# Pooling stage of a vision block: channel rows in the attend banks, Gram product and turn of two parts in one product

**Trace summary.** The page is one execution under the profiler, slowest core; times in us unless marked ns, Lnnn a source line. Parts: engine busy times, 40 slices in busy tenths (PEclk is TensorE's granted clock), DMA queues, the critical chain, the costliest instruction groups (busy, mean ns, idle before and its releaser), DMA issues. The chain is left out here.

```text
span 1627.9 us, 28157 instructions
## 1 busy us (share of the span) xinstructions
PE 1163.7 (71%) x7941; PEld 949.3 (58%) x7941; DVE 1178.1 (72%) x2668; ACT 776.4 (48%) x2097; POOL 650.1 (40%) x690
## 2 busy tenths in 40 slices
PE   0303243345789999999999998599999999999500
PEld 0203132133468777777777776488888888888400
DVE  5685988898667888888888986377656556556385
ACT  1433323433046555655556554366666666666300
POOL 6000000000023276766767667265676544444300
PEclk9999999999999999999999999799999999999855
DMA  9999999996000111111111111466777666666398
GB/s 379 426 428 377 399 411 402 386 426 213 1 1 12 42 66 36 39 39 38 39 36 41 37 38 46 115 194 193 235 222 225 188 181 184 187 177 183 120 343 326
DMA packets 150892, 302.46 MB, mean 186 GB/s; under 512 B 53105, under 2 KB 117027, under 8 KB 140067
## 3 DMA queue, kind: packets, MB, share of 16 engines
q1 hardware_dynamic: 100012, 244.46, 42.1%
q0 software_dynamic: 23280, 42.66, 7.9%
q10 hardware_dynamic: 27527, 14.48, 3.0%
HBM read 242.30 MB, written 58.88 MB: 185 GB/s over the span
## 5 line engine op out<-in xcount | busy, mean ns | idle before, releaser
L1824 POOL DMA_INDIRECT y_d<-work x224 | 217.4, 971 | 229.9 <-ACT work L1668 174.6
L1026 DVE TENSOR_REDUCE h<-h 128x14 f32<-128x3584 f32 x63 | 244.5, 3881 | 74.1 <-DMA h<-in_x_dram 74.1
L471 POOL DMA_INDIRECT slots_d<-h,work x256 | 249.9, 976 | 68.5 <-issue 65.3
L1636 PE MATMUL p_qt<-us,work 128*128 128x192 f32 x1344 | 231.8, 329 | 14.3 <-issue 14.3
L1636 PEld LDWEIGHTS p_qt<-us,work 128*128 128x128 f32 x1344 | 216.9, 190 | 27.8 <-issue 27.8
L846 ACT ACTIVATE h<-h 128x256 f32<-128x256 f32 x294 | 117.5, 401 | 229.1 <-DMA h<-in_x_dram 121.3
L778 POOL TENSOR_TENSOR work<-work 98x528 f32<-98x528 f32 x128 | 136.5, 1067 | 165.1 <-DVE s L1180 95.2
L1741 DVE TENSOR_TENSOR xtr<-p_kd,xtr 128x512 fp32r<-128x512 f32 x112 | 71.7, 682 | 141.0 <-ACT xtr L1685 141.0
L1459 PE MATMUL p_qt<-kuw,work 128*98 128x104 f32 x1536 | 149.2, 254 | 0.5 <-DVE kuw L1190 0.5
L1459 PEld LDWEIGHTS p_qt<-kuw,work 128*98 128x98 f32 x1536 | 148.3, 167 | 1.1 <-DVE kuw L1190 0.6
L1675 ACT ACTIVATE work<-p_qk,work 128x512 f32<-128x512 f32 x56 | 38.6, 689 | 158.8 <-PE p_qk L1627 158.7
(11 more groups left out here) (282 smaller groups left out, 2810.8 us busy)
## 6 DMA issues: line engine op xcount, KB each, us to landing
h<-in_x_dram SPq DMA_DIRECT2D x84, 1792.0 KB, 13.1
work<-slots_d SPq DMA_DIRECT2D x56, 400.0 KB, 3.7
work<-y_d SPq DMA_DIRECT2D x64, 294.0 KB
us<-in_L_ffn_W_dram SPq DMA_DIRECT2D x56, 288.0 KB
us<-in_L_ffn_W_dram SPq DMA_DIRECT2D x56, 192.0 KB
us<-in_L_ffn_W_dram SPq DMA_DIRECT2D x112, 96.0 KB
out_dram<-h ACTq DMA_DIRECT2D x32, 294.0 KB
work<-in_L_ffn_b_dram SPq DMA_DIRECT2D x56, 96.0 KB
```

The costliest lines, as they stand in the source:

```text
L471: pool.indirect_dma_start(out=slots_d[:, :], out_offset=bass.IndirectOffsetOnAxis(ap=hbi[:, k, n:n + 1], axis=0), in_=h2v[:, n, :], in_off ...
L1026: dve.tensor_reduce(strips[:, r % RING, s, :], xt[:, s, :].rearrange("p (k j l) -> p j k l", k=PATCH, l=PATCH), AX.XY, ALU.add).then_inc(p ...
L1636: mm = pe.matmul(p_qt[:, q // 2, D * (q % 2):D * (q % 2) + D], hid[:, m, 128 * q:128 * q + 128], w2t[:, s, m, :], start=(m == 0), stop=(m ...
L1824: pool.indirect_dma_start(out=y_d[:, :], out_offset=bass.IndirectOffsetOnAxis(ap=ydst[:, s, q:q + 1], axis=0), in_=ys[:, s, q, :], in_offs ...
```

**Old kernel.**

| what | value |
|---|---|
| time, median of 3 runs | 1626.58 us (1626.46 to 1626.89) |
| the profiled execution: time, span | 1629.69 us, 1627.9 us |
| mean granted TensorE clock | 0.963 |
| busy share PE / DVE / ACT / POOL | 71% / 72% / 48% / 40% |

**Task.**

```python
# x: 64 images, 12 channels, 224 x 224; patches of 16 x 16, so 14 x 14 = 196 tokens an image
pooled = x.reshape(64, 12, 14, 16, 14, 16).sum(axis=(3, 5))
h = einsum('bcij,ce->bije', pooled, channel_weights).reshape(64, 196, 192)
a = layernorm(h)                                   # its statistics follow from the 12 pooled channels
q, k, v = split_heads(a @ W_qkv)                   # 12 heads of 16
k1 = exp(k @ proj.T - |k|^2 / 2 - max(k @ proj.T)) # max over ALL keys of all images
q1 = exp(q @ proj.T - |q|^2 / 2 - rowmax)
h = h + normalised(q1 @ (k1.T @ v)) @ W_proj + b_proj
h = h + top2_of_8_experts(layernorm(h))            # gelu MLPs, hidden 384
```

**Patch.** Three things. (1) The channel rows are written to `p_qt`, a bank pair that before only the attend stage used, instead of `p_kd`; in the pooling rounds they no longer wait for the key-max tiles, and the four groups of part four and of part five are issued one by one between key-max products. (2) For parts four and five, the Gram product and the turn of a token tile are one product with a 24-column matrix, the Gram matrix beside the identity; part four's goes to `p_qk`, part five's to `p_m`. Part five's turns no longer wait for part four's normalisation to have read its banks; five of them are issued at once after two key-max tiles. (3) The second normalisation comes after key tile 90 instead of 91. `gram` moves to another place of on-chip memory and its identity half is filled by POOL.

```diff
@@ -86,7 +86,8 @@
 RING = 5
 PARTS_B = ((0, 16), (16, 32), (32, 48), (48, 56), (56, 64))
 NPARTS = len(PARTS_B)
-EASE = 8
+TURN0 = 5
+TILES4 = 2 * (PARTS_B[4][1] - PARTS_B[4][0])
 LN = 19
 ROOT = 1597463007.0
 XSL = 4
@@ -145,7 +146,6 @@
         vmask = sb("vmask", [NPART, 6])
 
         wvp = sb("wvp", [128, 2, GC])
-        gram = sb("gram", [C, C])
         w72 = sb("w72", [128, WC + HM], BF16)
 
         uu, end = carve(0, HT, [NT, K6], BF16)
@@ -175,6 +175,7 @@
         km, end = carve(end, KCH, [T // KCH], of=h2)
         cwg, end = carve(end, C + 1, [GC], of=h2)
         ind3, end = carve(end, 128, [HM], BF16, of=h2)
+        gram, end = carve(end, C, [2 * C], of=h2)
         assert end <= NT * GC
 
         kmx = sb("kmx", [128, 3])
@@ -273,6 +274,7 @@
         dup = sem("dup")
         us_ps = sem("us_ps")
         us_cp = sem("us_cp")
+        eye_set = sem("eye_set")
         km_ps = sem("km_ps")
         km_cp = sem("km_cp")
         km_fin = sem("km_fin")
@@ -724,7 +726,7 @@
                 pool.wait_ge(blank, 8)
                 pool.memset(ats[96:128, :, :, :], 1.0).then_inc(blank, 1)
                 pool.wait_ge(blank, 9)
-
+                pool.tensor_copy(gram[:, C:2 * C], ident[0:C, 0:C]).then_inc(eye_set, 1)
 
                 pool.iota(tab[:, 0:NE], pattern=[[-1, NE]], base=NE, channel_multiplier=0).then_inc(tables, 1)
                 pool.iota(tab[:, NE:2 * NE], pattern=[[REG, NE]], base=0, channel_multiplier=0).then_inc(tables, 1)
@@ -868,7 +870,7 @@
                 act.wait_ge(setup_p, 2)
                 act.copy(wall[:, 0:2 * D], p_kd[0:C, 0, 0:2 * D]).then_inc(setup_a, 1)
                 act.copy(w12t[:, :, :], p_qd[0:NPART, 0, 0:6 * C].rearrange("p (c n) -> p c n", c=6)).then_inc(setup_a, 1)
-                act.mul(gram[:, :], p_qd[0:C, 1, 0:C], 1.0 / D).then_inc(setup_a, 1)
+                act.mul(gram[:, 0:C], p_qd[0:C, 1, 0:C], 1.0 / D).then_inc(setup_a, 1)
                 act.copy(cwg[:, D:GC], p_qk[0:C + 1, 0:NE]).then_inc(setup_a, 1)
                 for g in range(2):
                     act.copy(wproj_s[:, g, D:GC], p_qk[0:NPART, 16 + 16 * g:16 + 16 * g + NE]).then_inc(setup_a, 1)
@@ -905,7 +907,7 @@
                     t0, t1 = tokens_of(p)
                     for n in range(t0 // GG, t1 // GG):
                         act.wait_ge(us_ps, n + 1)
-                        act.copy(us[0:KS, n * GG * HT:(n + 1) * GG * HT], p_kd[0:KS, n % 2, 0:GG * HT])\
+                        act.copy(us[0:KS, n * GG * HT:(n + 1) * GG * HT], p_qt[0:KS, n % 2, 0:GG * HT])\
                            .then_inc(us_cp, 1)
 
                 for r in range(5, ROUNDS):
@@ -1077,11 +1079,16 @@
                     t0, t1 = tokens_of(p)
                     n = t1 - t0
                     t = slice(t0, t1)
+                    if p < NPARTS - 2:
+                        rows = p_m[0:HT, 0:n * C].rearrange("p (t c) -> p t c", t=n)
+                        gram_rows = p_qk[0:HT, 0:n * C].rearrange("p (t c) -> p t c", t=n)
+                    else:
+                        both = (p_qk, p_m)[p - (NPARTS - 2)][0:HT, 0:2 * n * C].rearrange("p (t c) -> p t c", t=n)
+                        gram_rows, rows = both[:, :, 0:C], both[:, :, C:2 * C]
                     dve.wait_ge(pt_ps, p + 1)
-                    dve.tensor_copy(pt[:, t, :], p_m[0:HT, 0:n * C].rearrange("p (t c) -> p t c", t=n)).then_inc(ln1, 1)
+                    dve.tensor_copy(pt[:, t, :], rows).then_inc(ln1, 1)
                     dve.wait_ge(ln1, o + 1)
-                    dve.tensor_tensor(gp[:, t, :], p_qk[0:HT, 0:n * C].rearrange("p (t c) -> p t c", t=n), pt[:, t, :],
-                                      ALU.mult).then_inc(ln1, 1)
+                    dve.tensor_tensor(gp[:, t, :], gram_rows, pt[:, t, :], ALU.mult).then_inc(ln1, 1)
                     dve.wait_ge(ln1, o + 2)
                     dve.tensor_reduce(var1[:, 4, t], gp[:, t, :], AX.X, ALU.add).then_inc(ln1, 1)
                     dve.wait_ge(ln1, o + 3)
@@ -1132,9 +1139,11 @@
                         normalise(NORM_AT.index(r))
                 normalise(NPARTS - 2)
                 n0 = TOK * PARTS_B[NPARTS - 2][0] // KCH
-                key_max(max_span(2, MAX_AT[2][-1])[1], n0 + EASE)
+                left = max_span(2, MAX_AT[2][-1])[1]
+                turns = TURN0 + n0 - left - 2 - (2 * (PARTS_B[3][1] - PARTS_B[3][0]) // GG)
+                key_max(left, n0 + TILES4 - turns)
                 normalise(NPARTS - 1)
-                key_max(n0 + EASE, T // KCH)
+                key_max(n0 + TILES4 - turns, T // KCH)
                 dve.wait_ge(km_cp, T // KCH)
                 dve.tensor_reduce(kmx[0:KCH, 0:1], km[:, :], AX.X, ALU.max).then_inc(km_fin, 1)
 
@@ -1309,32 +1318,45 @@
                     if first == 0:
                         if p == NPARTS - 1:
                             pe.wait_ge(pc_last, 16)
-                            pe.wait_ge(ln1, LN * (p - 1) + 2)
                         else:
                             pe.wait_ge(pc_in, 16 * p + 16)
-                    for t in range(first, last):
-                        pe.matmul(p_qk[0:HT, C * t:C * t + C], pcr[:, at + HT * t:at + HT * t + HT], gram[:, :],
-                                  start=True, stop=True)
-                    for t in range(first, last):
-                        mm = pe.transpose(p_m[0:HT, C * t:C * t + C], pcr[:, at + HT * t:at + HT * t + HT], ident[0:C, 0:C])
+                    if p < NPARTS - 2:
+                        for t in range(first, last):
+                            pe.matmul(p_qk[0:HT, C * t:C * t + C], pcr[:, at + HT * t:at + HT * t + HT], gram[:, 0:C],
+                                      start=True, stop=True)
+                        for t in range(first, last):
+                            mm = pe.transpose(p_m[0:HT, C * t:C * t + C], pcr[:, at + HT * t:at + HT * t + HT],
+                                              ident[0:C, 0:C])
+                    else:
+                        dst = (p_qk, p_m)[p - (NPARTS - 2)]
+                        for t in range(first, last):
+                            mm = pe.matmul(dst[0:HT, 2 * C * t:2 * C * t + 2 * C],
+                                           pcr[:, at + HT * t:at + HT * t + HT], gram[:, :], start=True, stop=True)
                     if last == t1 - t0:
                         mm.then_inc(pt_ps, 1)
 
+                def channel_group(p, i):
+
+                    t0, t1 = tokens_of(p)
+                    g = t0 // GG + i
+                    if i == 0:
+                        pe.wait_ge(ln1, LN * p + LN)
+                        pe.wait_ge(dup, 3 * p + 3)
+                    if g > 1:
+                        pe.wait_ge(us_cp, g - 1)
+                    for t in range(GG):
+                        pe.matmul(p_qt[0:SH0, g % 2, HT * t:HT * t + HT],
+                                  uu[:, GG * g + t, 0:SH0], identb[0:HT, 0:HT], start=True, stop=True)
+                        mm = pe.matmul(p_qt[SH0:KS, g % 2, HT * t:HT * t + HT],
+                                       uu[:, GG * g + t, K6 - KS + SH0:K6], identb[0:HT, 0:HT],
+                                       start=True, stop=True)
+                    mm.then_inc(us_ps, 1)
+
                 def channel_rows(p):
 
                     t0, t1 = tokens_of(p)
-                    pe.wait_ge(ln1, LN * p + LN)
-                    pe.wait_ge(dup, 3 * p + 3)
-                    for g in range(t0 // GG, t1 // GG):
-                        if g - t0 // GG > 1:
-                            pe.wait_ge(us_cp, g - 1)
-                        for t in range(GG):
-                            pe.matmul(p_kd[0:SH0, g % 2, HT * t:HT * t + HT],
-                                      uu[:, GG * g + t, 0:SH0], identb[0:HT, 0:HT], start=True, stop=True)
-                            mm = pe.matmul(p_kd[SH0:KS, g % 2, HT * t:HT * t + HT],
-                                           uu[:, GG * g + t, K6 - KS + SH0:K6], identb[0:HT, 0:HT],
-                                           start=True, stop=True)
-                        mm.then_inc(us_ps, 1)
+                    for i in range((t1 - t0) // GG):
+                        channel_group(p, i)
                     pe.wait_ge(us_cp, t1 // GG)
 
                 def key_max(first, last):
@@ -1358,24 +1380,32 @@
                             n = tokens_of(p)[1] - tokens_of(p)[0]
                             turn_part(p, n * s // XS, n * (s + 1) // XS)
                     if r in NORM_AT:
-                        pe.wait_ge(km_cp, TOK * PARTS_B[NORM_AT.index(r)][0] // KCH)
                         channel_rows(NORM_AT.index(r))
 
-                left = range(max_span(2, MAX_AT[2][-1])[1], TOK * PARTS_B[2][1] // KCH)
-                for i, n in enumerate(left):
+                n0, n1, n2 = (TOK * at // KCH for at in (PARTS_B[2][1], PARTS_B[3][1], B))
+                groups = 2 * (PARTS_B[3][1] - PARTS_B[3][0]) // GG
+                left = max_span(2, MAX_AT[2][-1])[1]
```

(32 more changed lines are left out.)

**Forecast.** Behind the last image transfer, about 55 us, DVE's key reductions and normalisations, released by PE tile by tile, bound the path; 2.5 + 1.1 + 2.0 + 0.8 - 1.1 = 5.3 us saved gives 1621.3 us, range 1618.8 to 1624.0.

**After the run.** The kernel needs nearly the same time, 0.19% less.

The changed kernel took 1624.83 us (median of 20 executions, 1621.53 to 1629.5); the kernel before, timed beside it, took 1627.55 us (median of 20, 1623.21 to 1631.87). The ratio is 0.9981, with a 95% interval of 0.9972 to 0.9989, so 1.8 to 4.6 us less. The profiled execution has a span of 1623.2 us.

The account below looks back on a forecast made before the run.

Parts of the forecast that it names:

- The first wait: DVE's first 3.40 us standstill behind the last image transfer: about 0.9 us should stay, giving some 2.5 us.
- A tile step: Key tiles before the first gap: 0.98 us with a turn instead of 1.13, 0.95 with a channel group; seven give 1.1 us.
- The tiles with turns behind it: Behind the first gap: seven tiles instead of eight before the normalisation, at the lower price; 8.6 us become 6.6, 2.0 won.
- The stretch from the second normalisation to the tile behind the second wait: From the second normalisation's end: one tile more, three groups and a short gap make 7.7 us 6.9, 0.8 won.
- The late load of the last part's channels: Packets move until about 405.9, then PE works five turns 1.9 us: third reduction 1.1 us later, swallowing part four's 0.5 us.
- The normalisations: DVE's normalisations behind the last image transfer were to stay at 5.25 us.
- The strongest way to slower: PE turns: 24 fp32 columns cost twice twelve, a turn takes 0.75 us, total 1628 us; chance of slower overall 0.05.
- the waits taken out of the pooling rounds: Pooling rounds: looser waits could add a microsecond, but that stage keeps the transfers full, so nothing was counted.

**Why the prediction was right in its direction and wrong in its size.**

The forecast was 1621.3 us, within 1618.8 to 1624.0: 5.3 us less than the 1626.58 us known then. The change took off about 3.1 us (the ratio; 1.8 to 4.6), and 3.52 us in the trace, from the last image reduction on DVE (VectorE) to the reduction over all key maxima. The median came out at 1624.83 us, above the range, beside 1627.55 us of the kernel before in the same comparison; that this is 1 us more than the 1626.58 of the forecast is scatter between executions and adds to the miss. Where the time comes from was right: the end of the pooling stage, in which DVE waits for PE (TensorE) tile by tile. In the kernel before, DVE waited twice for 3.40 us there, while PE stood for the key-max banks to be reduced, worked the channel rows of a part in one bunch and waited for ACT's copies of them; these waits are 1.03 and 1.42 us now. The measured cause is this: the channel rows left the key-max banks and were issued between key products, which together with the new order of turns and tiles took 2.44 us off that stretch of 59.08 us (the changed kernel with Gram product and turn left apart), and the joined product took off another 1.08 us. With the bank moved alone the stretch was 1.23 us shorter.

Term by term, from the two traces:

- *The first wait gives 2.5 us.* Right. From the tile before it to the tile behind it 4.11 us became 1.73, so 2.4.
- *A tile step (one key tile to the next) costs 0.98 us with a joined turn and 0.95 us with a channel group (four token tiles turned back into channel rows); the seven steps before the first wait give 1.1 us.* This is the step that failed. The steps measured 1.07 and 1.08 us, and the seven gave 0.4 (7.93 to 7.53 us).
- *The tiles with turns behind it give 2.0 us, one tile fewer ahead of the normalisation.* They gave 1.5 (8.56 to 7.03 us), by the same price.
- *The stretch from the second normalisation to the tile behind the second wait gives 0.8 us.* It gave 0.4 (7.69 to 7.26 us): two steps with a group at 1.08, and 2.13 us across the wait. That wait is 1.42 us, and not the 0.9 that the forecast left of each, because two groups stand in it, one behind the other. (The tile is the fourteenth from the end, not the fifteenth, as the forecast had it.)
- *The late load of the last part's channels, behind which five early turns stand ahead of the third key tile, takes 1.1 us back, and swallows the 0.5 us of part four's joined turns.* It took 1.2, and those turns gave 0.3. With the load made early, by taking it from part four's images so that part five computes on part four's data, the stretch fell from 55.56 to 54.02 us: both amounts came back, and all of it reached the end.
- *The normalisations stay at 5.25 us.* They did.

The terms add up to 2.4 + 0.4 + 1.5 + 0.4 - 1.2 = 3.5 us. The missing 1.8 us are mostly the price of a step: ten steps with a turn at 0.09 us too little and five with a group at 0.13 make 1.55. The forecast took 0.38 us for the joined turn, its price by the busy time of a bunch; with the 0.62 us of a key tile that is 1.00, and it wrote 0.98. In start times a joined turn costs 0.33 us behind another one (two take 0.78, five 1.78), yet one alone between two key products holds PE for 0.45. The four transposes had seemed worth 0.12 us each by their busy time, 0.48 us. In start times the four turns took 1.77 us to the next key product (398.75 to 400.52), and joined they took 1.45 (398.87 to 400.32), so a transpose less saved 0.08 us in the bunch; with the joined product as the only edit the step went from 1.13 to 1.07 us. A channel group was put at 0.33 us (0.95 less 0.62); between key products it took 0.47 (412.87 to 413.34).

What this price consists of was shown by issuing the same turns by twos, behind every second key tile: the stretch shrank by 1.34 us with not one product fewer. One key tile and one turn take 1.07 us in alternation, and 0.48 and 0.33 in runs of their own kind, so PE loses 0.26 us in each round. Beside that time stands a weight load that starts only together with its product; that the load is the reason was not tested.

The strongest way to slower, that 24 columns cost twice 12, did not happen: four products took 1.52 us against 1.50. The Trainium skill, page TensorE: Matmul & The Clock Gate, section Back-to-back issue gap, puts a product of 1 to 64 columns at about 60 cycles (some 25 ns) whatever its width. The trace agrees that 12 and 24 columns cost alike, and not on the price: the eight records of the four joined products took 1.45 us from start to start, 0.18 us each.

The forecast counted nothing for the waits taken out of the pooling rounds, the stage before this stretch. Whether they bring anything is not shown. The last image reduction began at 392.10 us before and at 392.22 after, but over the seven traces of all kernels it began anywhere from 391.45 to 394.43, and a gain of a microsecond would be lost in that.

**What to carry to other kernels.**

Price a small instruction by start-to-start times in the neighbourhood where it will stand, not by its busy time in a bunch: here a product cost 0.33 us among its like and 0.45 us between others, and it made the neighbour 0.14 us dearer. When fillers are strewn between products that bind the path, put them in by twos if the buffers allow it (1.34 us in the trace here, too little to show in the times); and before moving work ahead, look at when its input lands, since an in-order engine holds back all that stands behind.

A bank conflict is only part of a wait: moving the rows to free banks took 0.35 and 0.86 us off two waits of 3.40 us; the rest was work that had to be placed elsewhere.

**What the runs showed of the hardware.**

The key products work on 128 rows in bf16. Each change tried here between them and another kind costs PE time. Within a run of key products the next tile's weight load starts 0.22 us ahead of its product (419.32 against 419.54), and the tile takes 0.48 us. At a change the load starts with its product (418.92 and 418.93 for a turn; 419.37 and 419.38 for the key tile behind it), and the key tile takes 0.62 us. Ahead of the turn the load path has stood idle for 0.36 us with no wait that the profile shows. The channel groups show the same though they are bf16 too.

Timeline of the changed kernel, weight loads only, then PE only:

```profile
412.87 0.13 PEld L1348 LDWEIGHTS p_qt<-identb,work 98*64 98x64 bf16 x1 [0.36 <-issue]
```

```profile
412.25 0.69 PE L1369 MATMUL p_kd<-w,us 128*112 128x264 bf16 x2
412.87 0.29 PE L1348 MATMUL p_qt<-identb,work 98*64 98x98 bf16 x1
...
413.34 0.69 PE L1369 MATMUL p_qd<-w,us 128*112 128x264 bf16 x2
```

So a change of type is not needed for it. Whether the rows, the columns or the position in the array decide was not tried.

The Trainium skill, page TensorE: Matmul & The Clock Gate, section The mechanism, says that the engine pulls a weight load ahead of running products when the load goes to a row group that doesn't conflict or to the background weight buffer. The trace agrees inside a run of one kind, with 0.22 us; at a change of kind it shows no such lead.

The start of the last image reduction lay between 391.45 and 394.43 us in the seven traces, while like steps behind it repeated to within 0.02 us and only the last load's landing moved by 0.14. Effects of one or two microseconds behind such a transfer-bound part show in the trace of one execution and hardly in ten timed ones. One thing stays open: in all six kernels the timed gain over the kernel before is smaller than that of the stretch, by 0.4 us (the change itself, 3.1 against 3.5) to 1.7 us (the joined product alone). Each interval is wide enough to hold the stretch's figure, so this may be scatter, or a little of the gain may be lost behind the stretch.
